# Linear attention and a selected expert on eight cores: five homes for the residual rows, weight gathers in another order, and the first own chunk's transposes and scores among the last chunks of the pass

## The chip, the cores and the metric

The kernel runs on the 8 cores of one Trainium2 chip. The time is that of the slowest core, in microseconds on the device. Each core works alone: cores 2b and 2b+1 share sequence b of four, and each owns 2048 of its 4096 positions. To get the attention state at its start, a core goes over the other half's keys and values too.

## The reference

```python
q, k, v = x @ Wq.T, x @ Wk.T, x @ Wv.T             # 16 heads, q and k 16 wide, v 64 wide
qf, kf = feature_map(q), feature_map(k)            # normalise over 16, then all 256 products
o = causal(qf @ kf.T) @ v / (sum + 1e-10)          # linear attention over 4096 positions
x = layernorm(x + o @ Wo.T)
sel = argmax(gelu(x[:, -1] @ Wp1 + bp1) @ Wp2 + bp2)   # one of 8 experts for each sequence
h = gelu(x @ W1[sel] + b1[sel])
out = (h @ W2[sel] + b2[sel]) @ Wo2 + bo
x = layernorm(x + 0.3 * out)
```

## The kernel before, in words

All five engines have one instruction stream each, written by hand, with counting semaphores between them. There are three stages.

The **pass** goes over 32 chunks of 128 positions, ci = 0 to 31: 16 of the other half, then the core's own 16. For a chunk TensorE makes q and k (L371), then V in two halves of 512 columns (L403), then adds the chunk before to the running state in PSUM (`state`, L418 and L421). ScalarE squares q and k (`square`), copies the V halves out (`v_out`, L712), takes a root (`root`, L702) and, for own chunks, copies the state as a prefix into `pre` (`prefix`, L728 and L729). VectorE normalises and makes the features (`var`, `scale`, `key_features`; L994 is the large product). V halves rotate over three PSUM banks. `state(ci)` needs the chunk's features, its V and, for own chunks, the prefix that was copied before it. On VectorE the features of own chunk 0 (`query_small(0)`, `query_features(0)`) are made in chunks 28 and 29.

The **attention stage** is a loop of 16 rounds over the own chunks. Round i has the output of chunk i in two halves (`output`, L498, L502, L509), the scores of chunk i+1 (`scores`, L479; squared by ScalarE at L784, masked by GpSimd at L244), transposes of queries and keys (`kq`, L459 to L462, copied at L768), of features (`qfT`, L469, copied at L774) and of the divided output (`oT`, L517, copied at L790), and the projection of chunk i-1 (`wo`, L527). Transposes use two PSUM banks in the order of the list `T_ORDER`, scores two others. VectorE in round i first adds the residual rows to the projection of chunk i-2 (`residual`, L1087), then divides the two halves (`divide`, L1073 to L1077), then makes features and statistics. Output and projection share the two bank pairs `pp`, so that TensorE's next output waits for VectorE's add. ScalarE writes the normed rows of chunk i-3 at the end of round i (`norm1`, L802), which frees the home of its residual rows.

The residual rows come from memory by SyncE (L336): chunk i goes to `xr[i % 3]`, one of three homes, and from chunk 3 on its load waits for the norm of chunk i-3. Ahead of the load of chunk 8 SyncE issues four transposes (L317) for the expert stage. The router's small steps run in rounds 0 to 3; with their result GpSimd gathers the selected expert's weights: W1 in two pieces of 4 MB of float32 after rounds 4 and 6 (L249), W2 in four pieces of 2 MB (L256), then WO2 in two pieces of 2 MB (L287, L288). W2 goes to the place of the prefixes `pre`, WO2 to that of the queries `xn`, so a piece waits until what lay there has been used.

Between pass and attention stage stand chunk 0's own steps: `kq(0)`, state(30), `qfT(0, 0)`, two scores, `qfT(0, 1)`, state(31), two scores and `router(0)`. After state(31) VectorE updates the totals `soth` (L1053, L1056), which also frees the banks for the first outputs (`sfree`).

The **expert stage** is dense: per 512 positions 16 hidden groups (L646), 8 groups of W2 (L671) and the last projection (L683).

Of the kernel before, what the change touches and what calls it, by code (L numbers as in the profile page):

```python
# [6 lines left out]
F32 = mybir.dt.float32  # L7
# [13 lines left out]
NO = 16  # L21
# [15 lines left out]
T_ORDER = [("kq", 0), ("qfT", 0), ("qfT", 1), ("rt", 0)]  # L37
# [8 lines left out]
NT = len(T_ORDER)  # L46

# [28 lines left out]
def g_r(st, dt):  # L76
# [6 lines left out]
        "x0 x1b x2 x3 x4 x5 xr0 xr1 xr2 w1 xt ph yh").split()  # L83


def build_nc():
# [12 lines left out]
    with ExitStack() as stack:  # L99
# [54 lines left out]
        sqb = ATT[:, 0:1024].bitcast(F32)  # L154
        crb = ATT[:, 1024:2048].bitcast(F32)
# [11 lines left out]
        xr = [XR[:, 1024 * i:1024 * (i + 1)] for i in range(3)]  # L167
        kT = [KQ[:, 896 * i:896 * i + 256] for i in range(2)]
# [26 lines left out]
        def _(eng):  # L195
# [63 lines left out]
            for j in range(NO - NX - 1, NO - 2):  # L259
                own_rows(j)  # L260
            eng.wait_ge(s["eoz"], 1)
            even_odd(0)
            even_odd(1)
            own_rows(NO - 2)
# [4 lines left out]
            for i in range(NO):  # L269
# [31 lines left out]
        def _(eng):  # L301
# [20 lines left out]
            for i in range(NO):  # L322
# [37 lines left out]
        def _(eng):  # L360
# [36 lines left out]
            def v_proj(ci):  # L397
                x = xt[ci % NX]
                for w in range(2):
                    n = 2 * ci + w  # L400
                    eng.wait_ge(s["v"], n - 2)
                    for k in range(8):
                        ins = eng.matmul(vb[n % 3], x[:, 128 * k:128 * (k + 1)], wv3[:, k, 512 * w:512 * (w + 1)],  # L403
                                         start=(k == 0), stop=(k == 7))
                    ins.then_inc(s["v_ps"], 1)
# [20 lines left out]

            begin()
            qk(2)
            state(0)
            for ci in range(2, 2 * NO):  # L430
                if ci != LAST and ci + 1 < 2 * NO:
                    qk(ci + 1)
# [870 lines left out]
```

## Time and profile before

| | us |
|---|---|
| median of 3 runs | 690.12 |
| lowest and highest | 689.68 and 695.79 |
| the profiled execution's own time | 695.79 |
| its span on the slowest core (core 4) | 694.1 |
| spans of its cores | 671.2 to 694.1 |
| TensorE busy, granted clock | 620.3, 0.948 |
| VectorE, ScalarE, GpSimd busy | 335.0, 305.7, 139.8 |

The profile is of one execution, on its slowest core. A matmul of 512 columns is shown with 379 ns though the next starts 216 ns later, so TensorE's busy share says little of its rate. The busy tenths and the transfers over the span, in 40 slices of 17 us:

```text
PE   1899999999899998988857686699999999999995
PEclk9999999999996799988898989999999999999998
DMA  8943693212003001992864770302030204020003
```

The pass fills slices 3 to 12, the attention stage 13 to 24.

### The profile page before, as it was taken

To read this page: it belongs to the slowest core of one execution; us is meant where nothing else is said; L and a number is where in the kernel's file an instruction comes from. 1 tells how busy PE (TensorE), PEld (TensorE's weight loads), DVE (VectorE), ACT (ScalarE), POOL (GpSimd) and SP (SyncE) were. 2 spreads that over 40 slices of the span, in tenths; PEclk is the share of its full clock that TensorE was granted. 3 is DMA by queue.
4 is the path that set the end of the run, shared out by engine and by line. 5 is a ranking of instruction groups with operands and counts; after the bars stand their busy time and mean duration, and the time that the engine had idled before them with its cause. 6 is when DMAs were issued, how large, how long until landed. Compare 5 with 4: busy or idle time off the path is not lost.

```text
span 694.1 us, 12517 instructions; the slowest of 8 cores (671.2 to 694.1 us)
## 1 busy us (share of the span) xinstructions
PE 620.3 (89%) x4283; PEld 318.3 (46%) x4283; DVE 335.0 (48%) x774; ACT 305.7 (44%) x474; POOL 139.8 (20%) x185
## 2 busy tenths in 40 slices
PE   1899999899998988857686699999999999999995
PEld 0455555445555554534353344444444444444442
DVE  5377877989987467746685440006000600060006
ACT  0333336455566366845474546215422542253224
POOL 4001101212114234522443304002200220022000
PEclk9999999999996799988898989999999999999998
DMA  8943693212003001992864770302030204020003
GB/s 150 190 72 47 92 138 47 47 29 40 11 31 93 2 2 35 172 199 32 175 124 91 126 148 0 62 0 93 0 61 1 122 1 61 1 121 1 1 0 152
DMA packets 29549, 48.03 MB, mean 69 GB/s; under 512 B 18464, under 2 KB 18480, under 8 KB 28336
## 3 DMA queue, kind: packets, MB, share of 16 engines
q0 software_dynamic: 6544, 23.08, 21.6%
q1 hardware_dynamic: 22944, 24.15, 12.6%
q8 instruction: 36, 0.59, 0.4%
q14 instruction: 25, 0.20, 0.1%
HBM read 57.71 MB, written 8.39 MB: 95 GB/s over the span
## 4 chain that ended last, share of the span: by engine, by line
PE 73%; DMA 9%; DVE 6%; ACT 4%; DVEq 3%; issue 3%; SPq 1%; POOL 1%; ACTq 0%; POOLq 0%
PE p L671 16%; PE p L646 15%; PE p L403 13%; PE p L683 7%; DMA xr<-xres 7%; PE p L371 6%; PE p L527 5%; DMA wproj<-xo 2%; PE p L418 2%; DVE xr L1087 2%; ACT qfT L774 1%; PE p L479 1%; SPq L317 1%; PE p L421 1%; DVEq L961 1%
## 5 line engine op out<-in xcount | busy, mean ns | idle before, releaser
L1203 DVE SCALAR_TENSOR_TENSOR xr<-p,feat 128x1024 f32<-128x1024 f32 x8 | 9.8, 1224 | 216.8 <-PE p L683 216.8
L646 PE MATMUL p<-x1T,wproj 128*128 128x512 bf16 x512 | 111.5, 379 | 0.6 <-ACT wo_h L870 0.6
L671 PE MATMUL p<-wo_h,pre 128*128 128x512 bf16 x512 | 111.2, 379 | 0.0
L403 PE MATMUL p<-wproj 128*128 128x512 bf16 x480 | 109.1, 380 | 0.0
L646 PEld LDWEIGHTS p<-x1T,wproj 128*128 128x128 bf16 x512 | 50.1, 98 | 61.2 <-issue 1.1
L671 PEld LDWEIGHTS p<-wo_h,pre 128*128 128x128 bf16 x512 | 50.1, 98 | 60.4
L244 POOL TENSOR_SCALAR_AFFINE_SELECT att<-att 128x512 bf16<-128x512 bf16 x64 | 54.8, 880 | 113.4 <-ACT att L784 113.1
L403 PEld LDWEIGHTS p<-wproj 128*128 128x128 bf16 x480 | 47.0, 98 | 54.5 <-issue 1.6
L712 ACT CAST vx<-p 128x512 bf16<-128x512 f32 x64 | 37.3, 588 | 62.4 <-PE p L403 62.4
L870 ACT ACTIVATE wo_h<-p,cf 128x512 bf16<-128x512 f32 x64 | 42.8, 687 | 47.6 <-PE p L646 47.6
L879 ACT ACTIVATE xn<-p,cf 128x512 bf16<-128x512 f32 x32 | 22.0, 688 | 88.5 <-PE p L671 88.5
L994 DVE TENSOR_TENSOR feat<-xn 128x2048 bf16<-128x2048 bf16 x47 | 60.4, 1284 | 0.5 <-issue 0.5
L298 POOL TENSOR_TENSOR feat<-vx,wproj 128x1024 f32<-128x1024 bf16 x8 | 16.9, 2136 | 201.0 <-DVE st L1221 174.0
L683 PE MATMUL p<-xn 128*128 128x512 bf16 x256 | 55.9, 379 | 0.0
L371 PE MATMUL p<-wproj 128*128 128x256 bf16 (+1 forms) x256 | 49.0, 336 | 2.6 <-DVE att L962 2.6
L1087 DVE TENSOR_TENSOR xr<-xr,p 128x1024 f32<-128x1024 f32 x16 | 19.5, 1221 | 53.4 <-DMA xr<-xres 32.7
L498 PE MATMUL p<-pre,qfT 128*128 128x65 bf16 x256 | 14.9, 206 | 29.4 <-DVE xr L1087 28.9
L683 PEld LDWEIGHTS p<-xn 128*128 128x128 bf16 x256 | 25.0, 98 | 30.2
L784 ACT ACTIVATE att<-p 128x512 bf16<-128x512 f32 x64 | 35.2, 611 | 2.5 <-PE p L479 2.5
L527 PE MATMUL p<-wo_h,oT 128*128 128x512 bf16 x128 | 36.3, 435 | 0.0
L527 PE MATMUL p<-wo_h,xn 128*128 128x512 bf16 x128 | 35.6, 431 | 0.0
L768 ACT COPY kq<-p 128x896 bf16<-128x896 bf16 x16 | 14.5, 907 | 47.9 <-PE p L509 44.4
(187 smaller groups left out, 797.0 us busy)
## 6 DMA issues: line engine op xcount, KB each, us to landing
xr<-xres SPq DMA_DIRECT2D x16, 512.0 KB, 6.9
out<-qfT SPq DMA_DIRECT2D x15, 512.0 KB, 2.6
wproj<-xo POOLq DMA_DIRECT2D x16, 256.0 KB, 5.4
wproj<-xw POOLq DMA_DIRECT2D x16, 256.0 KB, 3.9
wproj<-wv POOLq DMA_DIRECT2D x4, 512.0 KB, 15.9
wo_h<-wo POOLq DMA_DIRECT2D x1, 2048.0 KB, 19.4
xn<-wo POOLq DMA_DIRECT2D x2, 1024.0 KB, 15.8
pre<-wk SPq DMA_DIRECT2D x2, 512.0 KB, 5.4
```

Of the source, the lines that this page charges most:

```text
L244: eng.affine_select(a4, a4, pattern=[[0, 4], [1, 128]], compare_op=ALU.is_ge, fill=0.0, base=0, channel_multiplier=-1).then_inc(s["mask"], 1)
L371: ins = eng.matmul(qkb[n % 2][:, c0:512], x[:, 128 * k:128 * (k + 1)], wqk3[:, k, c0:512], start=(k == 0), stop=(k == 7))
L403: ins = eng.matmul(vb[n % 3], x[:, 128 * k:128 * (k + 1)], wv3[:, k, 512 * w:512 * (w + 1)], start=(k == 0), stop=(k == 7))
L527: ins = eng.matmul(pp[n % 2][:, 512 * w:512 * (w + 1)], OT[i % 2][:, 128 * k:128 * (k + 1)], WO[:, 1024 * k + 512 * w:1024 * k + 512 * (w ...
L646: ins = eng.matmul(g, W1E[:, 2048 * k + 128 * ft:2048 * k + 128 * (ft + 1)], x1t3[:, k, :], start=(k == 0), stop=(k == 7))
L671: ins = eng.matmul(g, W2E[:, 1024 * f + 128 * dt:1024 * f + 128 * (dt + 1)], HSB[:, 512 * f:512 * (f + 1)], start=(f == 0), stop=(f == 15))
L683: ins = eng.matmul(pp[n % 2][:, 512 * w:512 * (w + 1)], RT[:, 512 * k + 128 * tc:512 * k + 128 * (tc + 1)], WO2[:, 1024 * k + 512 * w:1024 ...
L712: eng.copy(v3[:, 8 * w:8 * (w + 1), 0:64], vb[n % 3].rearrange("p (h c) -> p h c", c=64)).then_inc(s["v"], 1)
L784: eng.activation(att[i % 2][:, 512 * u:512 * (u + 1)], sb[n % 2], AF.Square, scale=0.25).then_inc(s["s"], 1)
L870: eng.activation(HSB[:, 512 * ft:512 * (ft + 1)], g, AF.Gelu, bias=CF[:, C_B1 + ft:C_B1 + ft + 1]).then_inc(s["g"], 1)
L994: return eng.tensor_tensor(dst.rearrange("p (h d i) -> p h d i", d=8, i=16), window(x, 0, [[24, 16], [0, 8], [1, 16]]), window(x, 0, [[24, ...
L1087: eng.tensor_tensor(y, y, pp[n % 2][:], ALU.add).then_inc(s["p"], 1)
```

## The change

*Homes.* `res` has five homes, the three of `xr` and two in the first 4096 columns of `pre`, where the prefixes of chunks 0 to 3 lie. `RES` gives each chunk's home: five in turn for chunks 0 to 9, then the first three. A load waits for the norm of the chunk that was in its home before (`RES_PREV`): chunk i-5 for 5 to 12, chunk i-3 for 13 to 15. The loads of chunks 3 and 4 wait for the outputs that read those prefixes. The four transposes come after the load of chunk 12, where they stood ahead of that of chunk 8.

*Gathers.* W2's pieces 1, 2 and 3 leave after rounds 8, 10 and 12, piece 0 after round 13, since its place holds two homes; WO2's halves after rounds 11 and 14. Before, W2's pieces 0 to 3 left after rounds 9, 10, 11 and 13, and WO2 after round 14.

*Hand-over.* `router(0)` goes into chunk 29, `kq(0)` and `qfT(0, 0)` into chunk 30, `qfT(0, 1)` and the first score into chunk 31, each on TensorE and ScalarE. For this the last six V halves rotate over two banks, the first four transposes all use the third, and the first four scores use one bank. The scratch of the pass (`sqb`, `crb`) moves from `att` to `qfT`. VectorE makes chunk 0's features in chunks 25 and 26, `query_small` is split in two (`query_copy`), and `sfree` is raised after each part of the update of the totals. GpSimd's even_odd(0) and (1) go ahead of five `own_rows`.

```diff
+RES = [0, 1, 2, 3, 4, 0, 1, 2, 3, 4, 0, 1, 2, 0, 1, 2]
...
-T_ORDER = [("kq", 0), ("qfT", 0), ("qfT", 1), ("rt", 0)]
+T_ORDER = [("rt", 0), ("kq", 0), ("qfT", 0), ("qfT", 1)]
+NE = len(T_ORDER)
...
+T_BANK = [1 if _n < NE else _n % 2 for _n in range(NT)]
+V_BANK = [_n % 3 if _n < 4 * NO - 6 else (_n + 1) % 2 for _n in range(4 * NO)]
...
+        res = xr + [PRE[:, 2048 * i:2048 * (i + 1)].bitcast(F32) for i in range(2)]
...
-                if i in (9, 10, 11, 13):
-                    load_w2((9, 10, 11, 13).index(i))
-                if i == 14:
-                    eng.wait_ge(s["t_ps"], T_AT["kq", 10] + 1)
-                    eng.dma_start(WO2[:, 0:4096], d["wo2"][:, 0:4096]).then_inc(s["wo2_0"], 16)
-                    eng.dma_start(WO2[:, 4096:8192], d["wo2"][:, 4096:8192]).then_inc(s["wo2_1"], 16)
+                if i in (8, 10, 12):
+                    load_w2(i // 2 - 3)
+                if i == 13:
+
+                    eng.wait_ge(s["x1"], max(_j for _j in range(NO) if RES[_j] >= 3) + 1)
+                    load_w2(0)
+                if i in (11, 14):
+
+                    eng.wait_ge(s["t_ps"], T_AT["kq", 7 if i == 11 else NO - 1] + 1)
+                    k = (i - 11) // 3
+                    eng.dma_start(WO2[:, 4096 * k:4096 * (k + 1)],
+                                  d["wo2"][:, 4096 * k:4096 * (k + 1)]).then_inc(s["wo2_%d" % k], 16)
...
-                if i >= 3:
-                    eng.wait_ge(s["x1"], i - 2)
-                if i == 8:
-
-                    eng.wait_ge(s["t_ps"], T_AT["rt", 1] + 1)
+                if i in (3, 4):
+
+                    eng.wait_ge(s["p_ps"], p_o(1 if i == 3 else 3, 1) + 1)
+                elif RES_PREV[i] >= 0:
+                    eng.wait_ge(s["x1"], RES_PREV[i] + 1)
+                eng.dma_start(res[RES[i]], d["xres"][128 * i:128 * (i + 1), :]).then_inc(s["xr%d" % RES[i]], 16)
+                if i == 12:
                     transposes(0)
-                eng.dma_start(xr[i % 3], d["xres"][128 * i:128 * (i + 1), :]).then_inc(s["xr%d" % (i % 3)], 16)
...
+                v_half(ci, 0)
+                if ci == 2 * NO - 3:
+                    router(0)
+                if ci == 2 * NO - 2:
+                    kq(0)
+                if ci == 2 * NO - 1:
+                    state(ci - 1)
+                    qfT(0, 1)
+                    scores(0, 0)
+                v_half(ci, 1)
...
+                if ci == 2 * NO - 2:
+                    qfT(0, 0)
+                if ci < 2 * NO - 1:
+                    state(ci - 1)
...
+            query_copy(1)
...
-                                     p01[:].rearrange("p (a n) -> p a n", n=512)[:, :, 0:455], ALU.mult, ALU.add)
+                                     p01[:].rearrange("p (a n) -> p a n", n=512)[:, :, 0:455], ALU.mult,
+                                     ALU.add).then_inc(s["sfree"], 1)
```

Three places show how the instructions stand. SyncE in the attention stage, before: `xres` are the residual rows, `bo` a bias, the transposes those of the expert stage's first 512 positions.

```order
L336 DMA xr<-xres 128x1024 x6
L329 DMA wproj<-bo 128x1024
L336 DMA xr<-xres 128x1024 x2
L317 DMA_TRANSPOSE x1T<-vx 128x8x128 x4
L336 DMA xr<-xres 128x1024 x8
```

And of the change:

```order
L356 DMA xr<-xres 128x1024 x3
L356 DMA pre<-xres 128x1024 x2
L356 DMA xr<-xres 128x1024
L350 DMA wproj<-bo 128x1024
L356 DMA xr<-xres 128x1024 x2
L356 DMA pre<-xres 128x1024 x2
L356 DMA xr<-xres 128x1024 x3
L338 DMA_TRANSPOSE x1T<-vx 128x8x128 x4
L356 DMA xr<-xres 128x1024 x3
```

The transposes come after thirteen loads, where they came after eight; two loads at a time go to `pre`.

ScalarE from chunk 30 of the pass on (squares, V copies, root, prefix in two pieces, then the copies of kq and qfT and the first scores), before:

```order
L697 ACTIVATE att<-p 128x512
L712 CAST vx<-p 128x8x64 x2
L702 ACTIVATE tmp<-st,cf 128x32
L728 ACTIVATE pre<-p,cf 128x910
L729 ACTIVATE pre<-p,cf 128x390
L712 CAST vx<-p 128x8x64 x2
L768 COPY kq<-p 128x896
L728 ACTIVATE pre<-p,cf 128x910
L729 ACTIVATE pre<-p,cf 128x390
L774 COPY qfT<-p 128x1024
L784 ACTIVATE att<-p 128x512 x2
```

And of the change, from the square in chunk 30 on:

```order
L734 ACTIVATE qfT<-p 128x512
L748 CAST vx<-p 128x8x64
L777 COPY kq<-p 128x896
L748 CAST vx<-p 128x8x64
L783 COPY qfT<-p 128x1024
L739 ACTIVATE tmp<-st,cf 128x32
L764 ACTIVATE pre<-p,cf 128x910
L765 ACTIVATE pre<-p,cf 128x390
L748 CAST vx<-p 128x8x64
L764 ACTIVATE pre<-p,cf 128x910
L765 ACTIVATE pre<-p,cf 128x390
L783 COPY qfT<-p 128x1024
```

The kq copy and a qfT copy now stand ahead of the root (L739) and of both prefixes, and the first score ahead of the last V copy.

GpSimd in rounds 9 to 14 of the attention stage (masks L244, even-odd copies L237, then the gathers of W2, L256, and of WO2, L287 and L288), before:

```order
L256 DMA pre<-W,idx 128x4096
L244 AFFINE_SELECT att<-att 128x512 x4
L237 COPY xn<-xn 128x2x4x16 x2
L256 DMA pre<-W,idx 128x4096
L244 AFFINE_SELECT att<-att 128x512 x4
L237 COPY xn<-xn 128x2x4x16 x2
L256 DMA pre<-W,idx 128x4096
L244 AFFINE_SELECT att<-att 128x512 x4
L237 COPY xn<-xn 128x2x4x16 x2
L244 AFFINE_SELECT att<-att 128x512 x4
L256 DMA pre<-W,idx 128x4096
L244 AFFINE_SELECT att<-att 128x512 x4
L287 DMA xn<-wo 128x4096
L288 DMA xn<-wo 128x4096
```

And of the change, in rounds 8 to 12:

```order
L271 DMA pre<-W,idx 128x4096
L259 AFFINE_SELECT att<-att 128x512 x4
L252 COPY xn<-xn 128x2x4x16 x2
L259 AFFINE_SELECT att<-att 128x512 x4
L252 COPY xn<-xn 128x2x4x16 x2
L271 DMA pre<-W,idx 128x4096
L259 AFFINE_SELECT att<-att 128x512 x4
L252 COPY xn<-xn 128x2x4x16 x2
L308 DMA xn<-wo 128x4096
L259 AFFINE_SELECT att<-att 128x512 x4
L252 COPY xn<-xn 128x2x4x16 x2
L271 DMA pre<-W,idx 128x4096
```

A W2 piece leaves after round 8 already, and a half of WO2 between two pieces of W2; behind these rows stand the masks, the last W2 piece, the last masks and the other half of WO2.

## Rows read from the trace of the kernel before

**Rows 1.** The page's chain of work, shares of the span by engine.

```profile
PE 73%; DMA 9%; DVE 6%; ACT 4%; DVEq 3%; issue 3%; SPq 1%; POOL 1%; ACTq 0%; POOLq 0%
```

**Rows 2.** Stages: length, busy of PE, PEld, DVE, ACT, POOL, PEclk, DMA share, GB/s.

```profile
206.00:240.00 34.00, 29.79 (x352) 19.78 (x349) 19.55 (x49) 18.71 (x30) 11.66 (x19) 0.65 0.22 63
...
294.00:424.00 130.00, 97.53 (x847) 53.91 (x846) 69.43 (x154) 70.42 (x99) 38.90 (x53) 0.87 0.64 121
```

**Rows 3.** Waits from 206 to 424 us: who, for whom, total, times, longest.

```profile
DVE xr L1087 <- DMA xr<-xres: 32.7, 8, 7.1
...
PE p L498 <- DVE xr L1087: 28.9, 14, 5.3
```

**Rows 4.** VectorE's timeline, adds of chunks 3, 4, 5, 6, 12, 13: start, length.

```profile
275.09 1.22 DVE L1087 TENSOR_TENSOR xr<-xr,p 128x1024 f32<-128x1024 f32 x1 [2.19 <-PE p L527]
...
284.09 1.22 DVE L1087 TENSOR_TENSOR xr<-xr,p 128x1024 f32<-128x1024 f32 x1
...
297.80 1.22 DVE L1087 TENSOR_TENSOR xr<-xr,p 128x1024 f32<-128x1024 f32 x1 [4.49 <-DMA xr<-xres]
...
313.59 1.22 DVE L1087 TENSOR_TENSOR xr<-xr,p 128x1024 f32<-128x1024 f32 x1 [7.06 <-DMA xr<-xres]
...
384.09 1.22 DVE L1087 TENSOR_TENSOR xr<-xr,p 128x1024 f32<-128x1024 f32 x1 [2.99 <-PE p L527]
...
396.94 1.22 DVE L1087 TENSOR_TENSOR xr<-xr,p 128x1024 f32<-128x1024 f32 x1 [6.95 <-DMA xr<-xres]
```

**Rows 5.** Two rounds as stages, columns as in rows 2.

```profile
275.09:284.09 9.00, 7.98 (x94) 4.97 (x91) 7.69 (x18) 6.94 (x11) 6.87 (x10) 1.00 0.75 135
...
313.59:325.29 11.70, 9.59 (x74) 5.25 (x74) 7.18 (x18) 5.67 (x9) 3.57 (x5) 0.71 0.01 6
```

**Rows 6.** Core 0, adds of chunks 4 to 12 as one stage, columns as in rows 2.

```profile
285.01:364.18 79.17, 65.36 (x723) 40.59 (x728) 62.58 (x134) 54.89 (x79) 35.78 (x50) 0.96 0.72 150
```

**Rows 7.** Timeline of GpSimd and of SyncE's queue: start, length, line, operation.

```profile
293.89 0.98 POOL L249 DMA_INDIRECT wproj<-W,idx  x1
...
294.51 0.33 SPq L336 DMA_DIRECT2D xr<-xres  x1
...
326.61 6.72 SPq L317 DMA_TRANSPOSE x1T<-vx  x4
```

**Rows 8.** Landing times of residual loads, of L249 (W1), of L256 (W2).

```profile
DMA to landing us min/median/max: 3.6/6.9/19.0
...
DMA to landing us min/median/max: 18.8/19.3/19.8
...
DMA to landing us min/median/max: 11.9/12.5/13.8
```

**Rows 9.** Timeline of the hand-over, all engines: start, length, line, operation.

```profile
201.01 0.59 ACT L712 CAST vx<-p 128x512 bf16<-128x512 f32 x1 [1.08 <-PE p L403]
...
201.49 0.32 ACT L702 ACTIVATE tmp<-st,cf 128x32 f32<-128x32 f32 x1
...
205.79 0.91 ACT L768 COPY kq<-p 128x896 bf16<-128x896 bf16 x1
...
206.56 1.28 DVE L994 TENSOR_TENSOR feat<-xn 128x2048 bf16<-128x2048 bf16 x1
...
207.97 1.03 ACT L774 COPY qfT<-p 128x1024 bf16<-128x1024 bf16 x1
...
208.25 0.68 PE L418 MATMUL p<-vx,feat 128*128 128x65 bf16 x16 [0.34 <-ACT pre L729]
...
209.35 1.16 DVE L1053 SCALAR_TENSOR_TENSOR x1T<-x1T,cf,p 128x910 f32<-128x910 f32 x1 [1.51 <-PE p L421]
...
210.72 1.16 ACT L784 ACTIVATE att<-p 128x512 bf16<-128x512 f32 x2
...
211.52 2.43 POOL L244 TENSOR_SCALAR_AFFINE_SELECT att<-att 128x512 bf16<-128x512 bf16 x2 [0.65 <-ACT att L784]
...
215.25 0.69 DVE L1077 TENSOR_TENSOR osb<-p,tmp 128x512 bf16<-128x512 f32 x1
```

More of the change, by code:

```diff
@@ L263, in _ @@
             even_odd(1)
+            for j in range(NO - NX - 1, NO - 2):
+                own_rows(j)
             own_rows(NO - 2)
@@ L584, in router_out @@
                 ins.then_inc(s["p_ps"], 1)
-            eng.wait_ge(s["v"], 4 * NO - 2)
-            kq(0)
-            state(2 * NO - 2)
-            eng.wait_ge(s["v"], 4 * NO - 1)
-            qfT(0, 0)
-            eng.wait_ge(s["cr"], 2 * NO)
-            scores(0, 0)
-            eng.wait_ge(s["v"], 4 * NO)
+            begin()
+            qk(2)
+            state(0)
+            for ci in range(2, 2 * NO):
+                if ci != LAST and ci + 1 < 2 * NO:
+                    qk(ci + 1)
+                if ci == LAST:
+                    eng.wait_ge(s["cr"], LAST)
+                    eng.wait_ge(s["xlb"], 1)
+                    for k in range(8):
+                        ins = eng.matmul(qkb[(LAST + 1) % 2][0:1, 0:256], rtb[:, k:k + 1], wqk3[:, k, 0:256],
+                                         start=(k == 0), stop=(k == 7))
+                    ins.then_inc(s["qk_ps"], 1)
+                v_half(ci, 0)
[8 more added lines that the diff above has]
+                v_half(ci, 1)
+                if ci == LAST:
+                    qk(ci + 1)
+                if ci == 2 * NO - 2:
+                    qfT(0, 0)
+                if ci < 2 * NO - 1:
+                    state(ci - 1)
             scores(0, 1)
-            qfT(0, 1)
             state(2 * NO - 1)
@@ L761, in tuse @@
                 eng.wait_ge(s["t_ps"], n + 1)
-                return tb[n % 2]
+                return tb[T_BANK[n]]
             def kq(i):
@@ L822, in router @@
                     eng.copy(rtf[:, 200:208], t[:, 0:8]).then_inc(s["t"], 1)
-            kq(0)
-            prefix(NO - 1)
-            qfT(0, 0)
-            scores(0, 0)
+            eng.wait_ge(s["setup"], 1)
+            square(0)
+            root(0)
+            square(1)
+            v_out(0, 0)
+            v_out(0, 1)
+            root(1)
+            v_out(1, 0)
+            v_out(1, 1)
+            square(2)
+            root(2)
+            for ci in range(2, 2 * NO):
+                if ci == LAST:
+                    eng.wait_ge(s["qk_ps"], LAST + 2)
+                    eng.activation(sql, qkb[(LAST + 1) % 2][0:1, 0:256], AF.Square).then_inc(s["sq"], 1)
+                    eng.wait_ge(s["var"], LAST + 2)
+                    eng.activation(tmp[0:1, 0:16], st[0:1, 32:48], AF.Sqrt, bias=CF[0:1, C_EPS:C_EPS + 1],
+                                   scale=1.0 / 16).then_inc(s["std"], 1)
+                elif ci + 1 < 2 * NO:
+                    square(ci + 1)
+                v_out(ci, 0)
+                if ci == 2 * NO - 3:
+                    router(0)
+                if ci == 2 * NO - 2:
+                    kq(0)
+                if ci == 2 * NO - 1:
+                    prefix(NO - 1)
+                    qfT(0, 1)
+                    scores(0, 0)
+                v_out(ci, 1)
+                if ci == 2 * NO - 2:
+                    qfT(0, 0)
+                if ci == LAST:
+                    square(ci + 1)
+                if ci + 1 < 2 * NO:
+                    root(ci + 1)
+                if NO <= ci < 2 * NO - 1:
+                    prefix(ci - NO)
             scores(0, 1)
-            qfT(0, 1)
             scores(0, 2)
             scores(0, 3)
-            router(0)
             for i in range(NO):
@@ L1158, in _ @@
                     total()
+                    query_copy(2)
                     query_small(2)
@@ L1173, in _ @@
                 if i + 3 < NO:
+                    query_copy(i + 3)
                     query_small(i + 3)
```

134 lines of the change are left out of this document (53 added, 81 removed).

## The prediction

> **What bounds the kernel now.** I read the chain of work first. TensorE carries most of it, but 9% of the span is transfer, nearly all of it the loads of the residual rows [rows 1]. The stages say where. The pass up to 206 us and the experts from 424 us on keep TensorE busy throughout, as the tenths of the page show, and the change leaves their order alone but for the pass's last chunks. From 294 to 424 us, most of the attention stage, TensorE is busy for 97.5 of 130 us at a granted clock of 0.87; from 206 to 240 us the clock is 0.65, a mixture of the two levels, 1.2 and 2.4 GHz [rows 2]. The table of waits names the cause in the middle stage: VectorE's residual add (L1087) waits 32.7 us for its rows, and behind it TensorE's next output matmul (L498) waits 28.9 us for VectorE, because the add frees the PSUM bank [rows 3].
>
> The adds, one per chunk, are the clock of that stage; call the add of chunk i r(i), it stands at the head of round i+2. From r(3) to r(4) a round takes 9.00 us (275.09 to 284.09), with VectorE waiting for nothing. After it the adds of chunks 5, 6 and 13 wait 4.49, 7.06 and 6.95 us for their transfer, and r(4) to r(12) takes 384.09 - 284.09 = 100.0 us for eight rounds [rows 4]. A wait costs twice: the round from r(6) to r(7), which has no transfer wait, takes 11.70 us at a clock of 0.71, where the 9.00 us round had 1.00 [rows 5]. Core 0 makes the same eight rounds in 79.2 us at 0.96 [rows 6], so a pace near 9 us holds for longer than one round.
>
> Why the rows are late is in the issue times. The load of chunk 6 leaves at 294.51, 0.6 us after the second W1 gather (293.89), and it leaves then because it waits until chunk 3's norm has freed its home [rows 7]. It lands 19.0 us later; the W1 gathers take 18.8 and 19.8, the W2 gathers 11.9 to 13.8, and the quickest load of all 3.6 [rows 8]. A load is issued one round before its use, so it has 9 us and needs up to 19. Chunk 8's load stands besides behind four transposes, issued at 326.61 and 6.72 us long on SyncE [rows 7].
>
> **The change, part by part.** *Five homes.* From chunk 5 to 12 a load waits for the norm of chunk i-5, not i-3: it leaves two rounds earlier, 18 us at a pace of 9.00. It then has 27 us instead of 9 against a longest landing of 19.0 [rows 8]. The transposes go behind load 12, which nothing needs for three rounds. So r(4) to r(12) becomes 8 x 9.00 = 72.0 us, a gain of 28.0. That counts the waits and the slow rounds together. If the pace were only core 0's, it would be 79.2 and the gain 20.8.
>
> *Gathers in another order.* Loads 13, 14 and 15 return to three homes (13 waits for chunk 10's norm), and one W2 gather still leaves in round 13, just ahead of load 13. I therefore leave r(12) to r(13) at its 12.85 us [rows 4]: gain nothing, bounds +3 (W2 and WO2 pieces now leave in rounds 10 to 14, each 11.9 to 13.8 us long against 9 us between, so they are never idle) and -3.85 (no wait). From r(13) to the end of the span lie 297.2 us, and these I leave too: the pieces land some 20 us later in the count of rounds, W2 is first read after the 16 hidden groups, so that lateness is covered; uncovered it would cost its own 20 us. BO's load leaves earlier; nothing waits for it.
>
> *The hand-over.* Router(0), kq(0) and the two qfT go into chunks 29 to 31. TensorE's work is the same; ScalarE's order is what decides. Now the root for chunk 31 starts at 201.49 [rows 9]. In the changed order it stands behind the kq copy (0.91) and the qfT copy (1.03). Chunk 30's second V copy starts at 201.01 now; the router's and kq's matmuls, moved ahead of it on TensorE, put it at about 202.0. With 0.59 for itself, 1.03 for the qfT copy behind it and 0.32 for the root, the root ends at about 204.0 where it ended at 201.8, and VectorE, which was ready for it at 202.8, is 1.3 to 1.5 late with the last key features. The prefix copies (1.6 together) then end at 205.7, state(30) starts there and takes 0.9, prefix(15) ends at 208.6, then come one qfT copy, one score and a V copy (1.03, 0.6, 0.6), and state(31) starts at about 211.0, where it started at 208.25 [rows 9]. The first four scores share one bank, so each waits for ScalarE to empty it: two scores now take ScalarE 1.16 us together, and alternating with TensorE I count 1.2 us for each. The last mask then ends at about 215 (now 211.52 + 2.43 = 213.95). The totals' update, now at 209.35, comes at 212.1, and the second division of chunk 0, now done at 215.94, at about 218 [rows 9]. query_copy(1) lies in VectorE's idle time ahead of the update, 1.51 us; its two small copies I take at 0.5, which is what they cost uncovered. I take +2.0 us, between +3 (state(31) late by 2.75, nothing won behind it) and -1.3 (state(31) not late, and the scores that are done ahead of it save one turn of 1.2). Moving chunk 0's features to chunks 25 and 26 costs nothing, TensorE bounding those chunks; uncovered it is one feature product, 1.28 us [rows 9]. V on two banks costs nothing either, since ScalarE copies one half out while TensorE makes the other; where the kq copy goes ahead of it, the 0.91 of that copy is the price, and it is in the walk.
>
> **Sum**, against the profiled execution's own time: its span is 694.1 and its time 695.79. 695.79 - 28.0 + 0 + 2.0 = 669.8, so **670 us**. That execution lies 5.7 above the median of 690.12. The waits for transfers are what varies most between its own cores, and they go, so I take 670 for the median as well; if the 5.7 belongs to something that stays, it is 664.
>
> **The rivals.** *The loads are still late, a little.* A load beside a gather landed when the gather did (19.0 beside 19.8) [rows 8]. If every load takes 19.0 and one waits for the other, load 7, out one round ahead of 294.51, lands at about 304.5 and load 8 at 323.5, but r(8) would be due at 284.09 + 36 = 320.1: a wait of 3.4, a slow round after it (2.7), and perhaps 2 in the next: +8, 678 us; range 674 to 684. For it: W1's two gathers lie back to back. Against it: core 0 ran beside the same gathers and lost only 7.2 us in eight rounds [rows 6], and the median landing of a load is 6.9 [rows 8].
>
> The Trainium skill, DMA: Bandwidth & Descriptors, section on queues, rings and completion order, says that each engine serves its queues in turn, a packet from each. By that rule a load pays a large packet's time for each of its own, the mechanism of this rival, and the result would be 678 where the sum has 670. By that rule the landing of chunk 6's load, 19.0 beside 19.8, is what one expects, and this trace agrees.
>
> *The hand-over gains.* The stretch at the lower level is shorter, since TensorE has more work in one piece ahead of it. From 206 to 240 us it is busy for 29.8 us at a clock of 0.65, which is 19.4 us of work at full level [rows 2]; half of the difference is 5.2. With that and no delay: 670 - 2 - 5.2 = 663.
>
> *Nothing changes.* The gathers are packed closer, and the sixteen DMA engines have no room: the waits come back whole in rounds 10 to 15. Each of these six takes 12.5 us (100.0 / 8) and not 9.0: 670 + 21 = 691. Against it: from 294 to 424 their share is 0.64 [rows 2]; squeezed by 28 us it would be 83 of 102.
>
> *Slower.* The clock falls at the hand-over and does not come back, since a 9 us round leaves TensorE idle for one (busy 7.98) [rows 5]. Every round then takes 11.70 or more. Ten such rounds eat the gain of 27, thirteen (r(0) to r(13)) give 670 + 13 x 2.7 = 705. It decides from ten rounds on. Against it: the 9.00 us round itself was granted 1.00.
>
> **How the numbers follow.** Forecast 670 (664 to 677): 0.60. Late loads, 678: 0.20. Hand-over gains, 663: 0.12. Nothing changes, 691: 0.05. Slower, 705: 0.03. The range takes in the first three, with the spread of their bounds: 660 to 683. About 1% is what a measurement of this kernel can tell from no change. Faster by over 1% is below 683.2: the first and third whole, the second nearly, 0.91. Within 1%: 0.06. Slower: 0.03.
>
> **What would show it.** Right: no wait of the residual add for its rows from chunk 5 to 12, rounds of 9.0 to 9.3 us there at a granted clock of 1.00, loads 7 to 9 landing in under 27 us, one wait left at chunk 13 of 3 to 7 us, and state(31) 2 to 3 us later than now. Wrong: rounds over 10 us without a wait (another bound), waits at chunks 8 and 9 (the first rival), TensorE waiting for W2 or WO2 after the attention stage, or a stretch at half speed that goes on into the rounds.

## The result, and the profile after

The changed kernel takes 709.59 us (median; 704.73 to 715.12) where the kernel before takes 692.54 on the same chip: a ratio of 1.0271, 95% interval 1.0223 to 1.0318. It is **2.7% slower**, where 670 us and 3% faster were forecast. Single executions of some kernels, that of the kernel before among them, take 50 to 85 us longer at a lower clock on the four cores of one half of the chip; they are left out of the ratios. The profiled execution is 714.93 us with a span of 713.3, against 695.79 and 694.1 before. The list of cores shows what no core of the kernel before shows, two groups 40 us apart:

```profile
core 0: 660.8 us, clock 0.976
core 1: 704.3 us, clock 0.946
core 2: 661.3 us, clock 0.976
core 3: 713.3 us, clock 0.942
core 4: 659.5 us, clock 0.976
core 5: 696.9 us, clock 0.950
core 6: 662.1 us, clock 0.971
core 7: 693.5 us, clock 0.952
```

Four cores do what was forecast or better; on the other four something adds 30 to 50 us. The page is of the slowest, core 3. Its rows of TensorE's clock and of the DMA engines' load, in 40 slices of 17.8 us, and its chain of work with the shares by engine and by line:

```profile
PEclk9999999999995999999995569999999999999998
DMA  8934672222012024784999910301030203020003
...
PE 67%; DVE 8%; DMA 7%; SPq 7%; DVEq 4%; ACT 3%; issue 3%; POOL 1%; another core or an unknown queue 0%; ACTq 0%; POOLq 0%
PE p L708 15%; PE p L683 15%; PE p L424 12%; PE p L720 7%; SPq L338 7%; PE p L393 6%; DMA xr<-xres 5%; PE p L542 3%; DMA wproj<-xo 2%; PE p L439 2%; DVE xr L1135 1%; DVEq L1143 1%; DVEq L1003 1%; PE p L442 1%; DVE feat L1029 1%
```

In the digits of the clock there is one new hole, 5, 5 and 6 in the slices 22 to 24 (375 to 428 us). In the chain SyncE's queue has gone from 1% [rows 1] to 7%, all of it at L338, the DMA transposes of x1T; loads of residual rows (`xr<-xres`) hold 5%. The waits from 206 to 424 us, who, for whom, total, times, longest:

```profile
PE p L513 <- DVE xr L1135: 53.5, 9, 50.0
DVE xr L1135 <- DMA xr<-xres: 52.3, 1, 52.3
```

Before, the residual add waited 32.7 us in 8 pieces of at most 7.1 [rows 3]. Now it waits once, for 52.3. Which add that is stands in VectorE's timeline, the adds of chunks 4, 12 and 13 (start, length, operation, idle time before and what ended it):

```profile
284.84 1.21 DVE L1135 TENSOR_TENSOR pre<-pre,p 128x1024 f32<-128x1024 f32 x1
...
357.78 1.22 DVE L1135 TENSOR_TENSOR xr<-xr,p 128x1024 f32<-128x1024 f32 x1 [1.50 <-PE p L542]
...
415.97 1.22 DVE L1135 TENSOR_TENSOR xr<-xr,p 128x1024 f32<-128x1024 f32 x1 [52.29 <-DMA xr<-xres]
```

From r(4) to r(12) it is 357.78 - 284.84 = 72.9 us, where the kernel before took 100.0 [rows 4]: the five homes gave 27.1. From r(12) to r(13) it is 58.2 us, where it was 12.85: that step takes 45.3 back. The rest has hardly moved: r(4) comes 0.75 later, and r(13) to the end is 713.3 - 415.97 = 297.3 (before 297.2). Together 694.1 + 0.75 - 27.1 + 45.3 + 0.1 = 713.2. The first of these stretches and two pieces of the second as stages, columns as in rows 2:

```profile
284.84:357.78 72.94, 64.11 (x725) 39.61 (x721) 62.78 (x134) 55.78 (x81) 36.28 (x52) 1.00 0.83 134
...
358.00:378.00 20.00, 7.99 (x94) 4.89 (x92) 4.76 (x12) 7.36 (x11) 3.86 (x6) 0.83 1.19 152
378.00:404.00 26.00, 0.00 (x0) 0.00 (x0) 0.00 (x0) 0.00 (x0) 0.00 (x0) 0.50 1.39 34
```

The eight rounds run at a granted clock of 1.00 all through. From 378 to 404 us no engine does anything; TensorE is granted 0.50 (1.2 GHz), and the DMA engines are full by their records and move 34 GB/s.

Who holds load 13 is read from the queues. GpSimd and SyncE's queue on core 3:

```profile
330.46 0.96 POOL L271 DMA_INDIRECT pre<-W,idx  x1 [0.16 <-issue]
331.05 0.33 SPq L356 DMA_DIRECT2D xr<-xres  x1
...
339.86 0.59 POOL L308 DMA_DIRECT2D xn<-wo  x1
...
349.06 1.00 POOL L271 DMA_INDIRECT pre<-W,idx  x1 [0.15 <-issue]
...
357.94 0.95 POOL L271 DMA_INDIRECT pre<-W,idx  x1 [0.15 <-issue]
...
366.73 0.59 POOL L308 DMA_DIRECT2D xn<-wo  x1
...
331.43 46.51 SPq L338 DMA_TRANSPOSE x1T<-vx  x4
378.04 47.54 SPq L356 DMA_DIRECT2D xr<-xres  x3
```

Load 12 leaves at 331.05, and the four transposes behind it hold SyncE for 46.5 us (6.72 before [rows 7]). Load 13, next on that queue, leaves at 378.04. Core 2 has the same transfers in the same order, and there the four take 18.1 us and load 13 leaves as soon as chunk 10's norm is done:

```profile
328.13 18.12 SPq L338 DMA_TRANSPOSE x1T<-vx  x4
...
355.89 17.69 SPq L356 DMA_DIRECT2D xr<-xres  x3
```

That is 1.25 us after its add of chunk 12 (354.64). At the same distance load 13 of core 3 would have left at 359.0, so it is 19.0 us late. Once out it needs another 37.8 us, by the chain of waits (start, length, what), where on core 2 it needed 8.7:

```profile
378.04 37.84 DMA xr<-xres
```

So of the 48.1 us that core 3's step has over core 2's (58.2 against 10.06), 19.0 are the late issue and 29.1 the slow landing.

What the DMA engines did meanwhile: packets by queue (q0 is GpSimd's, q1 SyncE's; packets, MB, their time as a share of 16 engines), from 358 to 378 us and then from 378 to 404:

```profile
q0 software_dynamic: 390, 2.85, 69.8%
q1 hardware_dynamic: 758, 0.19, 48.8%
...
DMA packets 1464, 0.89 MB, mean 34 GB/s; under 512 B 1384, under 2 KB 1384, under 8 KB 1410
...
q1 hardware_dynamic: 1398, 0.44, 123.0%
q0 software_dynamic: 66, 0.44, 15.7%
```

In the first stretch 758 small packets take 0.488 x 16 x 20 us = 156 us, 206 ns each, and there are two of them to each of the gather's (573 ns each). In the second they take 366 ns each. The kernel before did its four transposes from 326.61 on between two gathers, with next to nothing else in flight:

```profile
DMA packets 4247, 1.16 MB, mean 116 GB/s; under 512 B 4224, under 2 KB 4224, under 8 KB 4245
...
q1 hardware_dynamic: 4245, 1.14, 85.0%
```

That is 326 to 336 us: four transposes are 4224 packets, and each takes 0.85 x 160 / 4245 = 32 ns. So they are 8.5 us of work when the DMA engines are free; in these two stretches of the changed kernel's core 3 a small packet takes six to eleven times as long.

### The profile page after: what moved, and what is told of

Its sections match the earlier page's. It is cut to its first block, busy times and chain, and to the rows that moved or that the text cites. A ratio compares the mean times of both kernels' runs of the same rounds, so it can differ in the third digit from the quotient of the medians.

```text
span 713.3 us, 12518 instructions; the slowest of 8 cores (659.5 to 713.3 us)
## 1 busy us (share of the span) xinstructions
PE 609.6 (85%) x4283; PEld 313.3 (44%) x4283; DVE 338.2 (47%) x774; ACT 305.3 (43%) x474; POOL 139.9 (20%) x185
## 3 DMA queue, kind: packets, MB, share of 16 engines
q1 hardware_dynamic: 22944, 24.15, 17.8%
## 4 chain that ended last, share of the span: by engine, by line
PE 67%; DVE 8%; DMA 7%; SPq 7%; DVEq 4%; ACT 3%; issue 3%; POOL 1%; another core or an unknown queue 0%; ACTq 0%; POOLq 0%
PE p L708 15%; PE p L683 15%; PE p L424 12%; PE p L720 7%; SPq L338 7%; PE p L393 6%; DMA xr<-xres 5%; PE p L542 3%; DMA wproj<-xo 2%; PE p L439 2%; DVE xr L1135 1%; DVEq L1143 1%; DVEq L1003 1%; PE p L442 1%; DVE feat L1029 1%
## 5 line engine op out<-in xcount | busy, mean ns | idle before, releaser
L748 ACT CAST vx<-p 128x512 bf16<-128x512 f32 x64 | 37.3, 588 | 57.5 <-PE p L424 57.5
L1135 DVE TENSOR_TENSOR xr<-xr,p 128x1024 f32<-128x1024 f32 x12 | 14.6, 1221 | 66.2 <-DMA xr<-xres 52.3
L513 PEld LDWEIGHTS p<-pre,qfT 128*128 128x128 bf16 x256 | 11.8, 101 | 61.6 <-issue 58.2
L799 ACT COPY xn<-p 128x1024 bf16<-128x1024 bf16 x8 | 8.1, 1012 | 63.1 <-PE p L532 63.1
L783 ACT COPY qfT<-p 128x1024 bf16<-128x1024 bf16 x32 | 33.0, 1031 | 1.9 <-PE p L475 1.9
```

The lines of the kernel that those rows point to most:

```text
L748: eng.copy(v3[:, 8 * w:8 * (w + 1), 0:64], vb[V_BANK[n]].rearrange("p (h c) -> p h c", c=64)).then_inc(s["v"], 1)
L783: eng.copy(QFT[:, 2048 * (i % 2) + 1024 * half:2048 * (i % 2) + 1024 * (half + 1)], t).then_inc(s["t"], 1)
```

## The experiments

The theory: the homes and the gathers' order give what was forecast; the loss is the place of the four transposes, behind load 12 and among transfers that follow each other without a gap. Rivals: the packed transfers alone are the cause (then the place of the transposes would not matter); the hand-over has a part in it; the transposes merely stand too early on SyncE's queue.

### The transposes behind load 11

```
-                if i == 12:
+                if i == 11:
                     transposes(0)
```

> The four transposes stand behind the load of chunk 11, one load earlier than in the changed kernel; all else is the changed kernel. Theory (place): in the changed kernel the transposes leave at 331 us, when a W2 gather has just been issued and four more transfers follow without a gap; their small packets wait behind the gathers', they take up to 52 us, and load 13 behind them on SyncE leaves at 378. One load earlier they leave at about 322, with one W2 gather of 11 us running out and 8 us free. They should land within 10 us, load 13 should leave near 357 and the add of chunk 13 wait 3 to 10 us on every core: slowest core near 665, time 664 to 675, no core at 700. Rival (gathers' order): the gathers alone are too many for the engines from round 10 on; then the place changes little and some cores still lie at 690 to 713, time 695 to 715. Rival (hand-over): the same, no change.

Measured: 670.16 us (668.61 to 670.61), before 692.57, ratio 0.9683 (0.9645 to 0.972). SyncE's queue on core 3, then core 1's adds of chunks 12 and 13:

```profile
324.49 7.97 SPq L338 DMA_TRANSPOSE x1T<-vx  x4
...
358.26 1.22 DVE L1135 TENSOR_TENSOR xr<-xr,p 128x1024 f32<-128x1024 f32 x1 [1.50 <-PE p L542]
...
371.47 1.22 DVE L1135 TENSOR_TENSOR xr<-xr,p 128x1024 f32<-128x1024 f32 x1 [7.31 <-DMA xr<-xres]
```

One number, 12 to 11, is worth 39 us and turns 2.7% slower into 3.2% faster. The transposes now lie ahead of the W2 gather of round 10, in a gap, and take 7.97 us instead of 46.51 (7.3 to 8.7 on the eight cores). The step from r(12) to r(13) takes 13.2 us on core 1, the longest of the eight, where the prediction had 12.85. All transfers are as packed as in the changed kernel, so the packing alone is not the cause.

### The transposes as early as before, with five homes

```
-                if i == 12:
-                    transposes(0)
+                if i == 8:
+                    transposes(0)
                 eng.dma_start(res[RES[i]], d["xres"][128 * i:128 * (i + 1), :]).then_inc(s["xr%d" % RES[i]], 16)
```

> The four transposes stand ahead of the load of chunk 8 as in the kernel before, all else is the changed kernel. With five homes that load leaves at about 294, next to the second W1 gather (8 to 20 us long, packets as large as W2's). Theory (place): what counts is a gather in flight, not the row on SyncE; the transposes then take 15 us and more beside W1 and the loads of chunks 8 and 9 are late, the adds of chunks 8 to 10 wait 5 to 40 us on some cores, time 680 to 710. Rival (gathers' order, the jam from round 10 on): transposes far ahead of it cost nothing and the jam stays, time as the changed kernel, 705 to 715, with the wait at chunk 13. Second rival (large packets do not matter, only two or more gathers in a row do): time 664 to 675.

Measured: 678.4 us (678.29 and 678.51), ratio 0.9809 (0.9763 to 0.9856). Core 5, SyncE's queue and the add of chunk 8:

```profile
293.60 18.79 SPq L338 DMA_TRANSPOSE x1T<-vx  x4
312.44 1.40 SPq L358 DMA_DIRECT2D pre<-xres  x2
...
328.09 1.22 DVE L1135 TENSOR_TENSOR pre<-pre,p 128x1024 f32<-128x1024 f32 x1 [8.71 <-DMA pre<-xres]
```

Beside W1's second gather the transposes hold SyncE for 18.8 us (16.3 to 26.5 on the eight cores), load 8 leaves behind them at 312.44, and its add waits 8.7. So beside this gather they are slow too, but the kernel takes 8 us more than with the transposes behind load 11, and not 39. That is 1.6 us below the range of the expectation. The next gather, W2's first, leaves at 310.97, 1.4 us before the transposes are through on this core, and no core is held for more than 26.5 us: a transfer that follows too early is not enough by itself. Moving them away from load 8 was right; it was the new place that was not.

### No WO2 half between the W2 pieces

```
-                if i in (11, 14):
+                if i == 14:
...
+                    for k in range(2):
```

> Both halves of WO2 leave after round 14, as in the kernel before; the transposes stay behind the load of chunk 12, all else is the changed kernel. Theory (place): the transposes at 331 us now have one W2 gather beside them (330 to 341) and then 7 us free before the next at 349, so they end by about 349, load 13 leaves on time at 357, time 665 to 680. Rival (gathers' order as such, tail): W2 and WO2 together still cover rounds 12 to 14, waits at chunk 13 stay at 40 us, 700 to 715.

Measured: 671.19 us (668.75 to 672.08), ratio 0.9693 (0.9653 to 0.9734). The transposes still stand behind load 12 and beside the same W2 gather; only the transfer of 339.86 is gone, so that the DMA engines run empty once. Core 1:

```profile
334.88 13.26 SPq L337 DMA_TRANSPOSE x1T<-vx  x4
...
DMA packets 3194, 2.32 MB, mean 166 GB/s; under 512 B 2936, under 2 KB 2936, under 8 KB 3064
...
q1 hardware_dynamic: 3048, 1.25, 40.5%
```

They take 13.3 us (12.3 to 13.8 on the eight cores) and not 37 and more, and the add of chunk 13 waits 4.2 to 6.0 us, no longer than with the transposes behind load 11. A gather in front is not enough for a jam: with its follower gone, no core has one. The packets are those of 334 to 348 us. Beside this gather (144 packets on GpSimd's queue) a packet of SyncE's takes 0.405 x 224 / 3048 = 30 ns, as in a quiet stretch. The 206 and 366 ns belong to the jam and not to a gather's company as such.

### The hand-over alone

Residuals in three homes, the gathers in the old order, the transposes ahead of load 8 as before; only the work on chunks 29 to 31, V on two banks, and chunk 0's earlier features stay.

```
-RES = [0, 1, 2, 3, 4, 0, 1, 2, 3, 4, 0, 1, 2, 0, 1, 2]
+RES = [_i % 3 for _i in range(16)]
...
-                if i in (8, 10, 12):
-                    load_w2(i // 2 - 3)
+                if i in (9, 10, 11, 13):
+                    load_w2((9, 10, 11, 13).index(i))
```

> The hand-over alone: chunk 0's transposes and scores among the last chunks, V on two banks there, features in chunks 25 and 26, on top of three homes, the gathers' old order and the transposes ahead of the load of chunk 8. From the changed kernel's trace the add of chunk 0 stands at 234.5 to 240.0 us on the eight cores, in the kernel before at 234.8 to 239.6. Theory: the hand-over is worth between -2 and +2 us and the failure is not in it; time within 1% of the kernel before, 685 to 697. Rival (hand-over costs): 697 to 705.

Measured: 691.87 us (median of 10), before 692.57, ratio 1.0 (0.997 to 1.0031). The hand-over costs nothing and gives nothing.

### The kernel before, with its transposes behind load 11

```
-                if i == 8:
-                    eng.wait_ge(s["t_ps"], T_AT["rt", 1] + 1)
-                    transposes(0)
                 eng.dma_start(xr[i % 3], d["xres"][128 * i:128 * (i + 1), :]).then_inc(s["xr%d" % (i % 3)], 16)
+                if i == 11:
+                    transposes(0)
```

> The kernel before with one thing moved: the four transposes stand behind the load of chunk 11, where that kernel has a W2 gather leaving 0.6 us ahead of the load (359.7) and one from round 10 just ended, and not ahead of chunk 8's. Theory (place): the transposes run beside that gather (12 us) and then have 12 us free until the next at 384, as in the run with both halves of WO2 after round 14, where they took 12 to 17 us. The load of chunk 12 leaves at about 374 for 369.6, still in time or 1 to 3 us late, while chunk 8's load is no longer behind them: time within 1% of the kernel before, 685 to 697. Rival (any gather beside transposes jams the engines for 50 us): 720 to 740.

Measured: 686.63 us (median of 6), before 691.15, ratio 0.9911 (0.9874 to 0.9948). That is inside the 1% that was expected. Core 7:

```profile
356.45 13.45 SPq L317 DMA_TRANSPOSE x1T<-vx  x4
```

Here they leave 1.0 us behind a W2 gather (355.45), as close as in the changed kernel, and nothing follows until 376.6: 13.5 us (12.4 to 14.5 on the eight cores), no jam. The time falls by 4.5 us. In the trace before, the add of chunk 8 waits 2.8 to 4.9 us for its rows on every core; here it waits on none.

### Everything but the hand-over, transposes behind load 11

```
+RES = [0, 1, 2, 3, 4, 0, 1, 2, 3, 4, 0, 1, 2, 0, 1, 2]
...
-                if i in (9, 10, 11, 13):
-                    load_w2((9, 10, 11, 13).index(i))
+                if i in (8, 10, 12):
+                    load_w2(i // 2 - 3)
...
+                if i == 11:
+                    transposes(0)
```

> Five homes and the gathers' new order with the transposes behind the load of chunk 11, but the hand-over of the kernel before. Against the run that has all of it and took 670.16 this gives the hand-over's price. Theory: between -2 and +2 us, as on the old homes (691.87 against 692.57), so 668 to 672. My prediction had the hand-over cost 2: 668. Rival (hidden on old homes, gains when nothing waits behind it): 673 to 678.

Measured: 670.87 us (668.78 to 671.64), ratio 0.9705 (0.967 to 0.9741). The kernel that has the hand-over too stood at 670.16 and 0.9683: 0.7 us by the times, 1.5 by the ratios, and inside either interval. The gain is wholly that of homes, gathers and the transposes' place.

### The neighbours exchanged: W2 gathers in place of the WO2 half

```
-                if i in (8, 10, 12):
-                    load_w2(i // 2 - 3)
+                if i in (10, 11, 12):
+                    load_w2(i - 9)
...
-                if i in (11, 14):
+                if i in (8, 14):
```

> The changed kernel, transposes behind the load of chunk 12, with the order of two transfers swapped: WO2's first half after round 8, W2's pieces 1, 2 and 3 after rounds 10, 11 and 12. What runs beside the transposes is now two W2 gathers in a row, not a W2 gather and a half of WO2. Theory (a gather in front and no gap behind it, of whatever kind): as bad as the changed kernel, transposes up to 50 us on some cores, a wait of 30 us and more at chunk 13, 695 to 715. Rival (it is the plain casting transfer of WO2 that holds the transposes up): 664 to 680.

Measured: 713.69 us (four executions, 699.85 to 717.33), before 691.15 (highest 694.91). There is no ratio with an interval, but all four lie above the kernel before. Core 1, SyncE's queue and the add of chunk 13:

```profile
332.53 45.30 SPq L338 DMA_TRANSPOSE x1T<-vx  x4
...
417.75 1.22 DVE L1135 TENSOR_TENSOR xr<-xr,p 128x1024 f32<-128x1024 f32 x1 [52.81 <-DMA xr<-xres]
```

The gathers leave at 331.56, 341.16 and 350.16, and the jam is of the same size as with the WO2 half: 45.3 us on SyncE, 52.8 at the add. So it does not need WO2's kind of transfer as the follower. It is rarer here: with spans over 680 us counted as jammed, 8 of 16 pairs of neighbouring cores have a jammed core, against 43 of 48 in the changed kernel.

### The last two pieces later

The kernel with the transposes behind load 11, and in it W2's piece 0 and WO2's second half moved behind the norm of chunk 12, so that loads 13 to 15 go ahead of them.

```
-                if i == 13:
-
-                    eng.wait_ge(s["x1"], max(_j for _j in range(NO) if RES[_j] >= 3) + 1)
+                if i == 15:
+
+                    eng.wait_ge(s["x1"], NO - 3)
...
-                if i in (11, 14):
+                if i in (11, 15):
```

> The run with the transposes behind load 11 (670.16), with W2's piece 0 and WO2's second half moved from rounds 13 and 14 to behind the norm of chunk 12 (round 15). In that run the add of chunk 13 waits for its rows on every core, 10.3 to 13.2 us after the add before, since W2's piece 0 leaves 1 us ahead of load 13. Theory (place, for plain loads): load 13 lands in 4 to 6 us, that add comes 9.0 to 9.5 us after the one before, chunk 14's without a wait too; the last pieces land by 400, before W2 is read at 405. Time 664 to 668. Rival (the wait moves to W2 or WO2, or the tail after chunk 13 takes it back): 669 to 675.

Measured: 667.18 us (median of 5, lowest 665.22), ratio 0.9647 (0.9614 to 0.968), the fastest of all. Core 2, adds of chunks 12 and 13:

```profile
360.50 1.22 DVE L1135 TENSOR_TENSOR xr<-xr,p 128x1024 f32<-128x1024 f32 x1 [1.50 <-PE p L542]
...
369.50 1.22 DVE L1135 TENSOR_TENSOR xr<-xr,p 128x1024 f32<-128x1024 f32 x1 [3.11 <-PE p L542]
```

The step to chunk 13 is 9.0 us, with no wait for a load. It had been 13.2. Of these 4.2 us, 2.5 arrive in the time (the ratio falls from 0.9683 to 0.9647, each against the kernel before on its own chip; 0.0036 x 692), and the two intervals overlap, so the size of it stays rough. The prediction's lower bound for this step was -3.85.

### The transposes behind load 15

```
-                if i == 12:
+                if i == 15:
                     transposes(0)
```

> The changed kernel with the four transposes behind the load of chunk 15, the last. They leave at about 375 us, when W2's piece 0 and WO2's second half still have 10 to 15 us to run and nothing follows them, and all residual loads are ahead of them. Theory (what hurts is a load behind the transposes on SyncE, and transposes with no gap behind them): the add of chunk 13 waits 3 to 10 us as in the run with the transposes behind load 11; the transposes land 10 to 20 us later, at 385 to 395, and the first hidden group, due at about 377, waits for them: +8 to +20 on 670, 678 to 690. Rival (place on the queue does not matter, the engines jam from round 10 on whatever SyncE sends): 700 and more with the wait at chunk 13.

Measured: 683.05 us (680.44 to 684.45), ratio 0.9871 (0.9812 to 0.9931). Core 1's transposes on SyncE's queue, and its waits from 370 to 400 us:

```profile
380.68 6.16 SPq L338 DMA_TRANSPOSE x1T<-vx  x4
...
PE p L683 <- DMA x1T<-vx: 9.2, 1, 9.2
...
DVE xr L1135 <- DMA xr<-xres: 6.2, 1, 6.2
```

No load stands behind them, they do not jam (6.2 us), and now they are what is late: TensorE's first hidden product waits 9.2 us for them. So load 12 and load 15 are both wrong places and load 11 is right; "later" was not a direction in which one could only win.

### One transpose at a time

```
-                if i == 12:
-                    transposes(0)
+                if 9 <= i < 13:
+                    transposes(0, i - 9)
...
-            def transposes(sc):
+            def transposes(sc, only=None):
 
-                for tc in range(4):
+                for tc in range(4) if only is None else (only,):
```

> The changed kernel with one transpose behind each of the loads of chunks 9, 10, 11 and 12, where it had four behind load 12. Gathers are in flight beside the first (W1's second piece) and the last two (W2's pieces). Theory: a single transpose beside a gather lands in 5 to 15 us, and the next load has a round or more behind it, so nothing piles up: no wait before chunk 13, 668 to 676. Rival (any transpose that meets gathers jams the queue): waits of 20 us and more on some cores, 690 to 715.

Measured: 669.85 us (668.95 to 670.97), ratio 0.9685 (0.9632 to 0.9738). Core 3:

```profile
322.65 2.82 SPq L338 DMA_TRANSPOSE x1T<-vx  x1
...
331.64 2.60 SPq L338 DMA_TRANSPOSE x1T<-vx  x1
```

The last one leaves at the very place where the four jammed, behind load 12, and holds SyncE for 2.6 us (1.2 to 3.0 on the eight cores). One transpose beside the packed transfers does no harm; four in a row do.

### The changed kernel once more

> The changed kernel once more, for a second trace. In its first trace one core of each pair (1, 3, 5 and 7) jammed, in each pair the one whose transposes left later and whose third transpose was issued near or after the next transfer (WO2's half). Theory: the same rule holds again, a core whose third transpose is issued more than 1 us ahead of WO2's half stays at 658 to 667, the others reach 685 to 715; the slowest 700 to 715. Rival (it is a matter of the core's number): the odd cores again.

Measured: 707.61 and 712.49 us. Cores 1, 3 and 5 jam again, core 7 does not (671.3 us; in the first trace 693.5). On core 1 the four transposes hold SyncE for 37.3 us this time (47.4 in the first trace).

The jam comes in both executions, but which core it takes is not fixed, so the rival falls. The rule that the expectation states from the first trace held: on cores 0, 2, 4, 6 and 7 the third transpose left 1.3 to 3.2 us ahead of WO2's half, and they span 659.8 to 671.3 us (core 7 is 4 us over the range); on cores 1, 3 and 5 it left with WO2's half or up to 1.3 us behind it, and they span 694.7 to 706.1 us.

## Why the prediction was wrong

**The step that failed** is in "Five homes": "The transposes go behind load 12, which nothing needs for three rounds." The part about who needs them holds. But the move had a cost that was put at nothing: what four DMA transposes do to the load behind them at the place where the change puts them. They held SyncE for 6.72 us where they stood before; at the new place they hold it for 46.5 us on core 3. What is queued behind them on SyncE is load 13: it leaves 19.0 us late and then lands in 37.8 us, where core 2, which does not jam, has 8.7. The order listing of the change shows a W2 gather and a WO2 half around that place, and the prediction itself says that these pieces leave "in rounds 10 to 14, each 11.9 to 13.8 us long against 9 us between, so they are never idle"; it used the sentence to price load 13 (up to +3) and not to ask what the transposes would meet. Put at 12.85 us, the step from r(12) to r(13) took 58.2 on core 3. With 12.85 in its place that core would have ended at 357.78 + 12.85 + 297.3 = 667.9.

The bound of that cost was to be had from the trace before only in part: it shows the transposes in a quiet gap, and a load beside a gather going from 3.6 to 19.0 us [rows 8]. The same factor of 5.3 on 6.72 us is an estimate of 35 us, which would have made the case of "slower", at 0.03, a serious one.

**Point by point.**

- *Homes, r(4) to r(12) in 72.0 us:* measured 72.9 at a granted clock of 1.00 (72.9 to 73.2 on the eight cores), no wait for rows in it. Right.
- *The gathers' order, r(12) to r(13) unchanged:* wrong as built, by 45.3 us, for the reason above; with the transposes behind load 11 it is 13.2 at the most, which is the forecast. From r(13) to the end 297.3 against 297.2: right, and W2 and WO2 were in time. They were so without a jam too: with the transposes behind load 11 core 1 has 297.6 there.
- *The hand-over, +2.0:* mis-sized. The root was to end at 204.0; it ends at 203.1. State(31) was to start at 211.0 and starts at 209.5, 1.26 later than before in place of 2.75. The totals' update was to come at 212.1 and the last mask to end at about 215; they come at 210.6 and end at 214.2. The second division ends at 216.2, against 215.94 before and 218 forecast:

```profile
210.61 1.16 DVE L1100 SCALAR_TENSOR_TENSOR x1T<-x1T,cf,p 128x910 f32<-128x910 f32 x1 [0.61 <-PE p L442]
...
215.51 0.69 DVE L1125 TENSOR_TENSOR osb<-p,tmp 128x512 bf16<-128x512 f32 x1
```

  The walk delayed ScalarE by too much. That the scores which are already done win back what state(31) loses is a reading of these times, not shown by a run. Alone the hand-over measures 0.0 (ratio 1.0), on top of the rest -0.7: what stays of it is nothing that can be measured.
- *The sum:* with the failing step mended the kernel takes 670.16 us, the sum had 669.8. Two misses cancel in it: the 2.0 of the hand-over did not come, and the rounds run at 9.12 and not 9.00 us (0.9), with 13.2 for 12.85 behind them (0.3). That the two times agree to 0.4 us is in part luck.
- *The rivals:* late loads (678) named chunks 8 and 9 as the place, and none was late there. The Trainium skill, DMA: Bandwidth & Descriptors, section on queues, rings and completion order, on which it leaned, says that an engine takes its queues in turn, a packet from each. The row of 358 to 378 us, where two of SyncE's small packets go with each of the gather's large ones, agrees in kind. The row of the run with no WO2 half between the W2 pieces does not show it: there 3048 packets of SyncE's go with 144 of the gather's, at 30 ns each. The rule was weighed for residual loads of 512 KB; the transfer that was hit is the one of 4224 packets, each under 512 bytes. From 378 us on the rule alone does not tell the time either: GpSimd's queue then has 66 packets in 26 us, and the small ones still take 366 ns each. "Slower" ended on the right side by a mechanism that did not take place: the clock stood at 1.00 in the rounds, and it fell to 0.50 only in TensorE's wait of 50 us. "The hand-over gains" (663) falls with the run of the hand-over alone. "Nothing changes" (691) expected waits back in rounds 10 to 15; in the first trace only the adds of chunks 13 and 14 wait for rows on the cores that do not jam, 5.5 us at most.

**What is shown and what is open.** Shown by runs: behind load 12 four transposes jam, on some cores and not on all, when a W2 gather has just left and another transfer follows before they are through (changed kernel, neighbours exchanged); they do not without the follower (13.3 and 13.5 us), nor in the gap (8.0), nor singly (2.6). These are conditions that the jam needs here; they are not enough for it, as half the cores of the first trace have them and do not jam. Read from the traces: what a jammed core waits for is load 13, which leaves late and lands late. Whether load 13 would be spared if it stood ahead of four jammed transposes is not shown, since behind load 15 they do not jam. Open is what in the DMA engines makes a small packet last 366 ns while GpSimd's queue moves 66 packets in 26 us.

## What to carry to other kernels

Price a moved DMA at its new place, by what is in flight there and by what stands behind it on its issuing queue, and not by who reads its result: here the same four transposes hold their queue for 8 us in a gap, for 12 to 26 beside a gather, and among transfers without a gap for 37 to 58 on the cores that jam and 13 to 27 on the others. Transfers of thousands of small packets go into a gap, or one at a time. And where a change packs transfers closer, look for each short wait that the packing takes the room from.

## What the hardware showed that was not expected

The jam takes one core of two neighbours (0 and 1, 2 and 3, 4 and 5, 6 and 7). In the 12 executions of the changed kernel there are 48 such pairs; counting a core whose span is over 680 us as hit, exactly one core is hit in 41 of them, both in 2, none in 5. One execution reads 710.6, 665.7, 709.7, 665.6, 713.5, 684.0, 700.5, 661.7 us for cores 0 to 7; the profiled one has the odd cores hit. Over all 12, cores 0 to 7 are hit 4, 7, 2, 9, 8, 5, 5 and 5 times, so it is not a matter of the core's number. The cores of a pair thus do affect each other, though the program moves nothing between them there.

Which core it is shows early. Three traces have jammed cores, the two of the changed kernel and the one with the neighbours exchanged. On the ten cores that jammed, the third transpose left at most 0.42 us ahead of the next transfer, or up to 2.3 us behind it; on the fourteen others it left 0.51 to 3.2 us ahead. Each of the ten is the core of its pair whose transposes left later, by 0.06 to 5.5 us. This is an order in time and not a cause that a run has changed. Nor is it all: with the transposes ahead of load 8 the next transfer comes some 17 us after the first transpose, and there one core's third transpose left 0.36 us behind it without a jam.

With four pairs, each of the twelve executions has at least one core hit, and the slowest core is the time: that is why the median moved as a whole, and why the cores that did well are not seen in it.
